# A recommender tower on one core: four column tiles of 32 behind the gathers, uniform small blocks, and masks from shifted floats

## The chip, the cores and the metric

The kernel runs on one core of a Trainium2 chip. The metric is the device time of one execution in microseconds (us). Times per instruction come from one profiled execution, which covers the same program. The engines are PE (TensorE), with its weight loads shown apart as PEld, DVE (VectorE), ACT (ScalarE), POOL (GpSimd) and SP (SyncE); DMA queues are issued from SP, ACT and POOL.

## The reference

For 512 samples, 26 embedding tables of 1,000 to 125,000 rows of 128 floats are looked up, one row a table. With the dense input they are 27 vectors of 128. All 351 dot products of two different vectors form `z`; the dense input is appended, and three layers follow (479 to 512 to 256 to 1).

```python
e = jnp.stack([tbl_0[ids[:, 0]], ..., tbl_25[ids[:, 25]]], axis=1)
combined = jnp.concatenate([e, dense_x[:, None, :]], axis=1)
z = jnp.einsum('bfd,bgd->bfg', combined, combined)[:, TRIU_I, TRIU_J]
h = jnp.concatenate([z, dense_x], axis=1)
h = jnp.maximum(h @ W_top1 + b_top1, 0.0)
h = jnp.maximum(h @ W_top2 + b_top2, 0.0)
y = h @ W_top3
```

## The kernel before

All is fp32. The tables are dealt with in two ways.

Sixteen tables are gathered: 64 indirect DMAs from POOL (L267), each of 128 rows, which is 8 samples of 16 features. They land in a ring of 24 buffers. The 64 gathers are grouped in 18 steps (`STEP_AT`): fifteen of four gathers (32 samples), then one of two, and two of one. For each step PE transposes the gathered rows (L466) into PSUM and ACT copies them into `emb` (L372). A gather waits until the step that used its buffer 24 gathers ago has been transposed.

Ten small tables (`ONEHOT`) are read whole. A table has 8 or 10 chunks of 128 rows, 86 in all. For each chunk DVE builds a mask of 128x512 (L293): the ids of the 512 samples, integers broadcast to all partitions, compared with the row number that each partition holds, which is read as a scalar per partition. ACT casts the table to a rounded part `high` (L363), DVE subtracts to get `low` (L302), for half a table at a time, and PE multiplies both with the mask (L451, L455) into one PSUM bank a table. ACT copies the bank to `emb` when the table is done (L367). Rings: 3 tables and id rows, 12 masks. SP loads ids and tables (L230, L236), and behind the last table the rest: the dense rows of `z`, the selection mask `second`, and the weights (L241 to L247). The dense input `x` itself is loaded in the middle (L238).

When all ten tables and `x` are in `emb`, the interactions begin (L481). A matmul takes two samples, 64 columns of weights, against 54 moving columns; the upper and lower half of PSUM's partitions take turns, so that two column tiles of 64 are in use. Half of the result is wanted, so DVE copies one half and overlays the other (L308, L310) into `merged`, and DVE and ACT spread `merged` into `z` by quadrant (the helper with L209), in pieces of 64 samples and, from sample 384 on, 32.

Layer 1 (L504) and layer 2 (L516) run on blocks of 192, 192 and 128 samples (`BLOCK_AT`). For the first two, weights of 128x128 are loaded and 192 columns stream. The last 128 samples go in four pieces of 32: the samples are the weights and `w1` streams (L541, four column tiles of 32), the result is turned round by a PE transpose (L553), copied again, and layers 2 and 3 follow (L560, L567).

PE, DVE and ACT each work through a fixed list. `jobs()` (L612) gives each job an engine, a time, its needs and an earliest start, and `plan()` (L680) takes the job that can start first, of equals the one with the longest path behind it. The transposes' earliest start comes from constants for the gathers' pace (L608). Where PE would be idle, the plan puts in matmuls on a blank tile (L576). At run time the engines keep to the list and wait for semaphores, so that a late transpose holds the matmuls behind it.

Of the kernel before, what the change touches and what calls it, by code (L numbers as in the profile page):

```python
# [26 lines left out]
HC_MAX = max(HC)  # L27
CHUNKS = [(e, c) for e in range(NH) for c in range(HC[e])]
# [9 lines left out]
PAIR = 2  # L38
# [3 lines left out]
CQ = 4  # L42
H1, H2 = 512, 256
C1, C2 = H1 // P, H2 // P
BLOCK_AT = [0, 192, 384, B]
BLOCKS = len(BLOCK_AT) - 1
BN = max(n - m for m, n in zip(BLOCK_AT[:-1], BLOCK_AT[1:-1]))
TAIL = B - BLOCK_AT[-2]
PIECE = PAD
PIECES = TAIL // PIECE  # L50
SPREAD_AT = list(range(0, BLOCK_AT[-2], 64)) + list(range(BLOCK_AT[-2], B + 1, PIECE))
SPREADS = len(SPREAD_AT) - 1
# [3 lines left out]
Z_RING = 3  # L56
WARM = 12
TABLE_RING = 3
MASK_RING = 12
# [26 lines left out]
def spreads_for(samples):  # L86

    return next(i + 1 for i in range(SPREADS) if SPREAD_AT[i + 1] >= samples)


def block_samples(n):
    return BLOCK_AT[n + 1] - BLOCK_AT[n]
# [6 lines left out]
def tower(nc, table, gather_ids, hot_tables, hot_ids, x_t, x_rows, second, w1, w2, b2, w3, out):  # L99
    with ExitStack() as ctx:  # L100
# [9 lines left out]
        ids_raw = sb("ids_raw", [P, 3, NGATHER], I32)  # L110
# [8 lines left out]
        chunk_row_i = sb("chunk_row_i", [P, len(set(HC)), HC_MAX], I32)  # L119
        chunk_row = sb("chunk_row", [P, len(set(HC)), HC_MAX], F32)  # L120
# [7 lines left out]
        merged = sb("merged", [P, B // GROUP, PAIR, MERGED], F32)  # L128
        second_sb = sb("second_sb", [P, GROUPS_MAX, PAIR, HALF], I32)
# [5 lines left out]
        h1 = sb("h1", [P, C1, BN], F32)  # L135
        h2 = sb("h2", [P, C2, BN], F32)
        tail_rows = sb("tail_rows", [P, PIECES, P], F32)
        h1_tail = sb("h1_tail", [P, C1, TAIL], F32)
        h2_tail = sb("h2_tail", [P, C2, TAIL], F32)
# [4 lines left out]
        p_1 = pb("p_1", [P, 2, 512], F32)  # L144
# [6 lines left out]
        x_in = sem("x_in")  # L151
        dense_in = sem("dense_in")
# [7 lines left out]
        chunk_row_ready = sem("chunk_row_ready")  # L160
        mask_ready = sem("mask_ready")
# [20 lines left out]
        tail_done = sem("tail_done")  # L182
        tail_rows_ready = sem("tail_rows_ready")
        tail_turned = sem("tail_turned")
        h1_tail_low_ready = sem("h1_tail_low_ready")
        h1_tail_high_ready = sem("h1_tail_high_ready")
        tail_l2_done = sem("tail_l2_done")
        tail_h2_ready = sem("tail_h2_ready")
        tail_l3_done = sem("tail_l3_done")
        tail_y_ready = sem("tail_y_ready")  # L190
        out_done = sem("out_done")
        N_DENSE = 10

        def step_columns(k, first, end):

            count = len(step_groups(k))
            return p_z[:, k % Z_RING, 0:count * PAIR * SLOTS].rearrange("p (g s c) -> p g s c", g=count, s=PAIR)[:, :, :, first:end]

        def step_merged(k, end):

            return merged[:, step_groups(k)[0]:step_groups(k).stop, :, 0:end]

        def copy_to_z(copy, i, s, signal):

            first, end = SPREAD_AT[i] // GROUP, SPREAD_AT[i + 1] // GROUP
            for j in range(4):
                dst = z[32 * j:32 * j + SLOTS, 0:columns(j), first * GROUP:end * GROUP]
                dst = dst.rearrange("p t (g s) -> p g t s", s=GROUP)
                last = copy(dst[:, :, :, s], merged[32 * s:32 * s + SLOTS, first:end, s % PAIR, j * CQ:j * CQ + columns(j)])  # L209
            last.then_inc(signal, 1)  # L210

# [3 lines left out]

        p_tail = [p_1[:, 0, 0:P]] * (PIECES - 1) + [p_t[:, STEPS % T_RING, 0:P]]
        p_turned = [p_1[:, 1, 0:P]] * (PIECES - 1) + [p_t[:, (STEPS - 1) % T_RING, 0:P]]
# [54 lines left out]
        def _(dve):  # L272
# [11 lines left out]
            def make_mask(e, h):  # L284

                if h == 0:
                    dve.wait_ge(hot_ids_in[e], 16)
# [501 lines left out]
```

## Time and profile before

| | us |
|---|---|
| the three runs | 121.90, 125.82 (median), 128.16 |
| the profiled execution's own time | 123.65 |
| its span | 121.8 |
| granted TensorE clock, mean of the span | 0.958 |
| PE busy | 102.1 |
| DVE busy | 84.5 |
| ACT busy | 61.5 |
| POOL busy | 79.0 |

The span reaches from the first to the last instruction in the trace. The own time of that execution is 1.85 us longer. Starts are counted from the span's start. An fp32 matmul stands in the trace as two passes, each with its own weight load, so counts of MATMUL are twice those of the code; a mask matmul has one pass for `high` and one for `low`.

### The profile page before, as it was taken

To read this page: it belongs to the slowest core of one execution; us is meant where nothing else is said; L and a number is where in the kernel's file an instruction comes from. 1 tells how busy PE (TensorE), PEld (TensorE's weight loads), DVE (VectorE), ACT (ScalarE), POOL (GpSimd) and SP (SyncE) were. 2 spreads that over 40 slices of the span, in tenths; PEclk is the share of its full clock that TensorE was granted. 3 is DMA by queue.
4 is the path that set the end of the run, shared out by engine and by line. 5 is a ranking of instruction groups with operands and counts; after the bars stand their busy time and mean duration, and the time that the engine had idled before them with its cause. 6 is when DMAs were issued, how large, how long until landed. Compare 5 with 4: busy or idle time off the path is not lost.

```text
span 121.8 us, 2682 instructions
## 1 busy us (share of the span) xinstructions
PE 102.1 (84%) x1029; PEld 82.1 (67%) x1030; DVE 84.5 (69%) x239; ACT 61.5 (51%) x148; POOL 79.0 (65%) x72
## 2 busy tenths in 40 slices
PE   6989869379999960299999599983999999999983
PEld 2346458268888840287887498873997999778760
DVE  5499999957999996048950089999788617289110
ACT  4224656350665836013132539994965737569332
POOL 2397988877879887778777686777777673000000
PEclk9999999968999999558999999999999999999999
DMA  3997777882777899941112121212212121000000
GB/s 85 241 360 237 236 207 180 309 259 96 164 244 283 170 278 219 365 134 43 46 27 65 43 69 44 67 46 59 57 43 65 48 63 44 5 0 0 5 0 1
DMA packets 6182, 14.94 MB, mean 123 GB/s; under 512 B 1765, under 2 KB 2021, under 8 KB 6027
## 3 DMA queue, kind: packets, MB, share of 16 engines
q1 hardware_dynamic: 3978, 10.32, 28.8%
q0 software_dynamic: 2048, 4.20, 11.9%
q10 hardware_dynamic: 144, 0.26, 0.6%
q8 instruction: 8, 0.13, 0.4%
q14 instruction: 4, 0.03, 0.1%
HBM read 14.77 MB, written 0.00 MB: 121 GB/s over the span
## 4 chain that ended last, share of the span: by engine, by line
PE 39%; POOL 34%; DMA 13%; issue 9%; DVE 2%; ACT 2%; DVEq 0%
POOL gathered L267 34%; DMA gathered<-in_table,row_ids 10%; PE p L504 9%; PE p L451 6%; PE p L455 6%; PE p L516 4%; PE p_z L481 4%; PE p_t L466 3%; DMA ids_raw<-in_gather_ids 3%; PE p_z L560 2%; PE p L541 2%; PE p L524 1%; PE p_t L541 1%; ACT z L209 1%; PE p_z L576 1%
## 5 line engine op out<-in xcount | busy, mean ns | idle before, releaser
L267 POOL DMA_INDIRECT gathered<-in_table,row_ids x64 | 78.1, 1221 | 22.2 <-issue 18.3
L293 DVE TENSOR_SCALAR mask<-hot_raw,chunk_row 128x512 fp32r<-128x512 int32 x86 | 36.8, 487 | 9.9 <-PE p L455 8.2
L451 PE MATMUL p<-mask,high 128*128 128x512 f32 x86 | 36.4, 424 | 0.0
L455 PE MATMUL p<-mask,low 128*128 128x512 f32 x86 | 35.6, 414 | 0.5 <-DVE low L302 0.4
L209 ACT COPY z<-merged 27x64 f32<-27x64 f32 (+1 forms) x80 | 21.5, 269 | 9.4 <-DVE merged L310 8.2
L466 PE MATMUL p_t<-identity,gathered 128*128 128x128 f32 x64 | 10.9, 297 | 14.4 <-DMA gathered<-in_table,row_ids 14.4
L455 PEld LDWEIGHTS p<-mask,low 128*128 128x128 f32 x86 | 17.3, 201 | 5.3 <-DVE low L302 1.8
L367 ACT COPY emb<-p 128x512 f32<-128x512 f32 x10 | 11.2, 1122 | 18.0 <-PE p L455 18.0
L451 PEld LDWEIGHTS p<-mask,high 128*128 128x128 f32 x86 | 17.5, 203 | 3.7
L466 PEld LDWEIGHTS p_t<-identity,gathered 128*128 128x128 f32 x64 | 7.9, 150 | 16.9 <-DMA gathered<-in_table,row_ids 14.1
L363 ACT CAST high<-tab 128x512 fp32r<-128x512 f32 (+1 forms) x20 | 12.2, 655 | 12.8 <-DMA tab<-in_hot_table 12.8
L209 DVE COPY z<-merged 27x64 f32<-27x64 f32 (+1 forms) x80 | 17.1, 214 | 1.3
L481 PEld LDWEIGHTS p_z<-emb 128*64 128x64 f32 x512 | 15.8, 138 | 2.7 <-issue 2.1
L481 PE MATMUL p_z<-emb 128*64 128x54 f32 x512 | 17.0, 223 | 0.7 <-DVE merged L310 0.4
L372 ACT COPY emb<-p_t 128x512 f32<-128x512 f32 (+2 forms) x18 | 9.5, 540 | 10.3 <-PE p_t L466 10.0
L302 DVE TENSOR_TENSOR low<-tab,high 128x512 fp32r<-128x512 f32 (+1 forms) x20 | 14.5, 725 | 0.0
L308 DVE COPY merged<-p_z 128x224 f32<-128x224 f32 (+2 forms) x18 | 6.5, 360 | 10.8 <-PE p_z L481 10.6
L504 PE MATMUL p<-z,w_sb 128*128 128x192 f32 x64 | 11.4, 331 | 0.0
L504 PEld LDWEIGHTS p<-z,w_sb 128*128 128x128 f32 x64 | 10.3, 190 | 0.2
L310 DVE COPY_PREDICATED merged<-second_sb,p_z 128x208 f32<-128x208 int32 (+2 forms) x18 | 6.9, 384 | 0.6
L516 PE MATMUL p<-h,w_sb 128*128 128x192 f32 x32 | 5.6, 329 | 0.0
L580 PE MATMUL p<-blank 128*128 128x512 bf16 x12 | 4.5, 550 | 1.2 <-DVE blank L273 1.2
(45 smaller groups left out, 45.0 us busy)
## 6 DMA issues: line engine op xcount, KB each, us to landing
tab<-in_hot_table SPq DMA_DIRECT2D x6, 512.0 KB, 5.2
hot_raw<-in_hot_ids SPq DMA_DIRECT2D x10, 256.0 KB, 4.6
tab<-in_hot_table SPq DMA_DIRECT2D x3, 640.0 KB, 5.6
gathered<-in_table,row_ids POOLq DMA_INDIRECT x64, 3.8
w_sb<-in_w SPq DMA_DIRECT2D x1, 1024.0 KB
w_sb<-in_w SPq DMA_DIRECT2D x1, 512.0 KB
tab<-in_hot_table ACTq DMA_DIRECT2D x1, 256.0 KB, 3.3
tab<-in_hot_table SPq DMA_DIRECT2D x1, 256.0 KB, 5.1
```

The source lines that it names most:

```text
L209: last = copy(dst[:, :, :, s], merged[32 * s:32 * s + SLOTS, first:end, s % PAIR, j * CQ:j * CQ + columns(j)])
L267: nc.gpsimd.indirect_dma_start(gathered[:, g % G_RING, :], None, table, bass.IndirectOffsetOnAxis(row_ids[:, g:g + 1], 0)).then_inc(gather ...
L293: nc.vector.tensor_scalar(mask[:, m % MASK_RING, :], hot_raw[:, e % TABLE_RING, :], chunk_row[:, size, c:c + 1], None, ALU.is_equal).then_ ...
L302: nc.vector.tensor_tensor(low[:, slot, half(e, h)], tab[:, slot, half(e, h)], high[:, slot, half(e, h)], ALU.subtract).then_inc(low_ready, 1)
L363: nc.scalar.copy(high[:, e % TABLE_RING, half(e, h)], tab[:, e % TABLE_RING, half(e, h)]).then_inc(high_ready, 1)
L367: nc.scalar.copy(emb[:, :, NG + e], p_1[:, e % 2, :]).then_inc(hot_copied, 1)
L451: nc.tensor.matmul(p_1[:, e % 2, :], high[:, slot, c * D:(c + 1) * D], mask[:, m % MASK_RING, :], start=(c == 0), stop=False)
L455: last = nc.tensor.matmul(p_1[:, e % 2, :], low[:, slot, c * D:(c + 1) * D], mask[:, m % MASK_RING, :], start=False, stop=(c == HC[e] - 1))
L466: last = nc.tensor.transpose(p_t[:, k % T_RING, i * P:(i + 1) * P], gathered[:, g % G_RING, :], identity[:])
L481: last = nc.tensor.matmul(p_z[64 * half:64 * half + 64, k % Z_RING, i * w:(i + 1) * w], emb[:, first:first + PAIR, :], emb[:, first:first ...
L504: last = nc.tensor.matmul(p_1[:, bank, at:at + block_samples(n)], w1_sb[:, t, c * P:(c + 1) * P], z[:, t, BLOCK_AT[n]:BLOCK_AT[n + 1]], st ...
L516: last = nc.tensor.matmul(p_2_of[n][m][:, 0:size], w2_sb[:, c, m * P:(m + 1) * P], h1[:, c, 0:size], start=(c == 0), stop=(c == C1 - 1))
```

## The change

- Interactions: one sample a matmul, 32 columns of weights and 27 moving columns, in turn on four column tiles of 32. `merged` and `second` lose the dimension of two.
- Blocks: seven of 64 samples and two of 32, each with its own spread, layers 1, 2 and 3. Layers 1 and 2 load weights of 32 columns and stream the block's samples, in turn on the four column tiles. `h1`, `h2` and layer 1's PSUM are rings of two. The old tail with its turned rows is gone. `y` is copied out of PSUM twice, for 256 samples each.
- Masks: for all tables but the first, ACT turns the ids into floats, `row - id`, and DVE compares these with the immediate `-c`. SP may load the next ids as soon as the shift has read them. The ring has 14 masks.
- Loads: `x` and all dense loads are issued behind the landing of the last table. `second` has a semaphore of its own.
- The ids of the gathers: row limits and offsets come as one column each, 66 columns of integers in place of 192.
- The plan: new constants for the gathers' pace (two, for before and after 50 us), new job times, blank matmuls placed where PE's gap begins.

```diff
-BLOCK_AT = [0, 192, 384, B]
+BLOCK_AT = list(range(0, B - 63, 64)) + [B - PAD, B]
...
+BN = 64
+Y_SAMPLES = 256
...
+L_RING = 2
-MASK_RING = 12
+MASK_RING = 14
...
-                if e >= TABLE_RING:
-                    sp.wait_ge(mask_ready, FIRST_CHUNK[e - TABLE_RING + 1])
+                if e == TABLE_RING:
+                    sp.wait_ge(mask_ready, FIRST_CHUNK[1])
+                if e > TABLE_RING:
+                    sp.wait_ge(hot_ids_ready, e - TABLE_RING)
...
-                if e == NH // 2:
-                    sp.dma_start(x_sb[:], x_t).then_inc(x_in, 16)
+            sp.wait_ge(tab_in[NH - 1], 16)
+            sp.dma_start(x_sb[:], x_t).then_inc(x_in, 16)
+            sp.dma_start(second_sb[:], second).then_inc(second_in, 16)
...
-            nc.vector.scalar_tensor_tensor(ids_clamped[:], ids_raw[:, 0, :], 0.0, ids_raw[:, 1, :], ALU.max, ALU.min).then_inc(ids_step, 1)
+            nc.vector.tensor_scalar(ids_clamped[:], ids_raw[:, 0:NGATHER], 0.0, ids_raw[:, NGATHER:NGATHER + 1],
+                                    ALU.max, ALU.min).then_inc(ids_step, 1)
...
+                    if e == 0:
+                        nc.vector.tensor_scalar(mask[:, m % MASK_RING, :], hot_raw[:, 0, :],
+                                                chunk_row[:, SIZES.index(HC[0]), c:c + 1], None, ALU.is_equal).then_inc(mask_ready, 1)
+                    else:
+                        nc.vector.tensor_scalar(mask[:, m % MASK_RING, :], hot_shifted[:, e % TABLE_RING, :],
+                                                float(-c), None, ALU.is_equal).then_inc(mask_ready, 1)
...
+            def shift_ids(e):
+
+                if e == 1:
+                    act.wait_ge(chunk_row_ready, 1)
+                act.wait_ge(hot_ids_in[e], 16)
+                if e >= TABLE_RING:
+                    act.wait_ge(mask_ready, FIRST_CHUNK[e - TABLE_RING + 1])
+                nc.scalar.activation(hot_shifted[:, e % TABLE_RING, :], hot_raw[:, e % TABLE_RING, :], ACT.Identity,
+                                     bias=chunk_row[:, SIZES.index(HC[e]), 0:1], scale=-1.0).then_inc(hot_ids_ready, 1)
...
-                w = PAIR * SLOTS
                 for i, g in enumerate(step_groups(k)):
-                    for half in range(2):
-                        first = g * GROUP + half * PAIR
-                        last = nc.tensor.matmul(p_z[64 * half:64 * half + 64, k % Z_RING, i * w:(i + 1) * w],
-                                                emb[:, first:first + PAIR, :], emb[:, first:first + PAIR, 0:SLOTS],
+                    for s in range(GROUP):
+                        last = nc.tensor.matmul(p_z[PAD * s:PAD * s + PAD, k % Z_RING, i * SLOTS:(i + 1) * SLOTS],
+                                                emb[:, g * GROUP + s, :], emb[:, g * GROUP + s, 0:SLOTS],
                                                 start=True, stop=True)
...
+            def layer1(n):
+
+                pe.wait_ge(z_low_copied, (n + 1) * len(LOW_QUADRANTS))
+                pe.wait_ge(z_high_copied, (n + 1) * len(HIGH_QUADRANTS))
+                if n == 0:
                     pe.wait_ge(dense_in, 16 * N_DENSE)
                     pe.wait_ge(hot_copied, NH)
+                if n >= L_RING:
+                    pe.wait_ge(h1_low_ready, n - L_RING + 1)
+                    pe.wait_ge(h1_high_ready, n - L_RING + 1)
+                for c in range(C1):
+                    for t in range(CQ):
+                        for i in range(0, P, PAD):
+                            last = nc.tensor.matmul(l1_columns(n, c, c + 1)[i:i + PAD, 0], w1_sb[:, t, c * P + i:c * P + i + PAD],
+                                                    z[:, t, BLOCK_AT[n]:BLOCK_AT[n + 1]], start=(t == 0), stop=(t == CQ - 1))
+                last.then_inc(l1_done, 1)
...
+                        for i in range(0, P, PAD):
+                            last = nc.tensor.matmul(l2_columns(n, m)[i:i + PAD], w2_sb[:, c, m * P + i:m * P + i + PAD],
+                                                    h1[:, n % L_RING, c, 0:block_samples(n)], start=(c == 0), stop=(c == C1 - 1))
...
-GATHER_AT, GATHER_STEP, GATHER_LANDS = 4.7, 1.33, 3.2
-HANDOVER = 0.12
+GATHER_AT, GATHER_STEP, GATHER_STEP_HOT, GATHER_LANDS = 4.4, 1.26, 1.42, 3.0
+HOT_UNTIL = 50.0
+HANDOVER = 0.15
```

## Rows read from the trace of the kernel before

**Rows 1.** The page, busy time and share of the span of each engine

```profile
PE 102.1 (84%) x1029; PEld 82.1 (67%) x1030; DVE 84.5 (69%) x239; ACT 61.5 (51%) x148; POOL 79.0 (65%) x72
```

**Rows 2.** The page, the chain that ended last, its shares by engine

```profile
PE 39%; POOL 34%; DMA 13%; issue 9%; DVE 2%; ACT 2%; DVEq 0%
```

**Rows 3.** Windows of the gathers alone (L267): stretch, length, busy (count), clock, DMA

```profile
4.61:48.76 44.15, 37.14 (x24) 0.96 0.79 231
...
63.55:101.93 38.38, 29.23 (x31) 1.00 0.20 55
```

**Rows 4.** Timeline of DVE: start, time of the group, instruction and count

```profile
6.09 1.68 DVE L293 TENSOR_SCALAR mask<-hot_raw,chunk_row 128x512 fp32r<-128x512 int32 x4 [1.67 <-DMA hot_raw<-in_hot_ids]
7.68 0.69 DVE L302 TENSOR_TENSOR low<-tab,high 128x512 fp32r<-128x512 f32 x1
8.28 1.67 DVE L293 TENSOR_SCALAR mask<-hot_raw,chunk_row 128x512 fp32r<-128x512 int32 x4
...
41.00 0.82 DVE L302 TENSOR_TENSOR low<-tab,high 128x640 fp32r<-128x640 f32 x1
```

**Rows 5.** Timeline of POOL, three gathers beside different masks

```profile
11.77 2.68 POOL L267 DMA_INDIRECT gathered<-in_table,row_ids  x1 [0.31 <-issue]
...
28.23 1.18 POOL L267 DMA_INDIRECT gathered<-in_table,row_ids  x1 [0.31 <-issue]
...
55.00 1.01 POOL L267 DMA_INDIRECT gathered<-in_table,row_ids  x1 [0.30 <-issue]
```

**Rows 6.** Windows of all engines: PE, PEld, DVE, ACT, POOL busy, clock, DMA

```profile
6.00:66.80 60.80, 49.63 (x212) 38.58 (x211) 48.10 (x106) 25.81 (x37) 50.43 (x35) 0.92 0.66 197
66.80:84.30 17.50, 13.36 (x368) 12.06 (x365) 13.06 (x47) 12.42 (x37) 13.23 (x15) 1.00 0.20 56
84.30:104.50 20.20, 19.86 (x199) 18.33 (x201) 13.59 (x50) 13.11 (x42) 13.36 (x15) 1.00 0.18 50
```

**Rows 7.** Groups by line and form: busy, mean ns of one, idle before

```profile
L481 PEld LDWEIGHTS p_z<-emb 128*64 128x64 f32 x512 | 15.8, 138 | 2.7 <-issue 2.1 <-DVE merged L310 0.5
L209 ACT COPY z<-merged 27x64 f32<-27x64 f32 x36 | 10.9, 304 | 4.0 <-DVE merged L310 3.3
L504 PEld LDWEIGHTS p<-z,w_sb 128*128 128x128 f32 x64 | 10.3, 190 | 0.2
L209 ACT COPY z<-merged 27x32 f32<-27x32 f32 x36 | 8.8, 245 | 5.3 <-DVE merged L310 4.9
L372 ACT COPY emb<-p_t 128x512 f32<-128x512 f32 x15 | 8.8, 586 | 10.3 <-PE p_t L466 10.0
L541 PEld LDWEIGHTS p<-w_sb,z 128*32 128x32 f32 x96 | 2.6, 109 | 0.7 <-issue 0.6
L403 ACT ACTIVATE h_tail<-p_z,b_sb 128x128 f32<-128x128 f32 x2 | 0.7, 367 | 1.8 <-PE p_z L560 1.8
```

**Rows 8.** The chain that ended last, in order of time: start, us, what

```profile
41.80 9.15 DMA gathered<-in_table,row_ids
...
81.02 3.26 DMA gathered<-in_table,row_ids
...
84.98 2.60 PE p L504 x16
```

**Rows 9.** Timeline of PE, the first interactions

```profile
69.08 6.90 PE L481 MATMUL p_z<-emb 128*64 128x54 f32 x224
```

**Rows 10.** Windows of 20 ns on the tail's layer 1 (L541): PE, PEld

```profile
104.61:104.63 0.02, 0.02 (x5) 0.02 (x5) 1.00 0.00 0
104.63:104.65 0.02, 0.02 (x8) 0.02 (x7) 1.00 0.00 0
```

**Rows 11.** Timeline of SP: the first and last dense loads, and the output

```profile
39.49 1.41 SPq L241 DMA_DIRECT2D z<-in_x_rows  x4
...
43.37 0.45 SPq L247 DMA_DIRECT2D b_sb<-in_b  x1
...
120.21 0.26 SPq L251 DMA_DIRECT2D out_y<-y  x1
```

**Rows 12.** DMA issues by line: size of one

```profile
w_sb<-in_w SPq DMA_DIRECT2D x1, 1024.0 KB
```

More of the change, by code:

```diff
@@ L406, in layer3_out @@
-            def layer3_out(n):
-                if n == BLOCKS - 1:
-                    act.wait_ge(tail_l3_done, 1)
-                else:
-                    act.wait_ge(l3_done, n + 1)
-                size = block_samples(n)
-                nc.scalar.copy(y[:, BLOCK_AT[n]:BLOCK_AT[n + 1]],
-                               p_2_of[n][0][0:1, 0:size]).then_inc(y_ready if n < BLOCKS - 1 else tail_y_ready, 1)
+                for m in range(C2):
+                    last = nc.scalar.activation(h2[:, n % L_RING, m, 0:block_samples(n)], l2_columns(n, m),
+                                                ACT.Relu, bias=b2_sb[:, m:m + 1])
@@ L415, in _, with y_out @@
+                last.then_inc(h2_ready, 1)
+            def y_out(i):
+                act.wait_ge(l3_done, last_block_of_y(i) + 1)
+                first, end = i * Y_SAMPLES, (i + 1) * Y_SAMPLES
+                nc.scalar.copy(y[:, first:end], l3_columns(first, end)).then_inc(y_ready, 1)
             for what, *i in ACT_ORDER:
+                if what == "shift":
+                    shift_ids(*i)
                 if what == "high":
@@ L564, in tail_layer3 @@
-            def tail_layer3():
-                for c in range(C2):
-                    pe.wait_ge(tail_h2_ready, c + 1)
-                    last = nc.tensor.matmul(p_2_of[-1][0][0:1, 0:TAIL], w3_sb[:, c:c + 1], h2_tail[:, c, :],
-                                            start=(c == 0), stop=(c == C2 - 1))
-                last.then_inc(tail_l3_done, 1)
             def fill(k, n):
@@ L642, in jobs @@
+        job(dve, 0.22 + 0.1 * n, [("interact", k)], "merge", k)
+    for n in range(BLOCKS):
+        size = block_samples(n)
+        merges = [("merge", steps_for(BLOCK_AT[n + 1]) - 1)]
         for s in LOW_QUADRANTS:
-            job(dve, 0.6 + 0.0225 * groups, merges, "spread", i, s)
+            job(dve, 0.69 + 0.0045 * size, merges, "spread", n, s)
         for s in HIGH_QUADRANTS:
-            job(act, 0.78 + 0.0245 * groups, merges, "spread_act", i, s)
-    def spread_done(samples):
-        i = spreads_for(samples) - 1
-        return [("spread", i, s) for s in LOW_QUADRANTS] + [("spread_act", i, s) for s in HIGH_QUADRANTS]
@@ L677, in jobs @@
+    for i in range(B // Y_SAMPLES):
+        job(act, 0.38, [("layer3", last_block_of_y(i))], "y_out", i)
     return out
@@ L706, in plan @@
             start = max([at, free[engine]] + [end[n] + (HANDOVER if todo[n][0] != engine else 0) for n in needs[key]])
-            this = (max(start, free[engine] + 0.05), -remaining(key), key)
+            this = (max(start, free[engine]), -remaining(key), key)
             if best is None or this < best:
@@ L737 @@
     first = np.array([sum(rows[:i]) for i in range(NG)], ids.dtype)
-    kinds = (ids[:, GATHERED], np.array(rows, ids.dtype) - 1, first)
-    gather_ids = np.stack([np.broadcast_to(v, (B, NG)).reshape(NGATHER, P).T for v in kinds], axis=1)
+    gather_ids = np.concatenate([ids[:, GATHERED].reshape(NGATHER, P).T] +
+                                [np.tile(v, P // NG)[:, None] for v in (np.array(rows, ids.dtype) - 1, first)], axis=1)
     hot_ids = ids[:, ONEHOT].T
```

284 lines of the change are left out of this document (83 added, 201 removed).

## The prediction

> **What bounds the kernel now.** I read the page's busy shares first: PE is busiest at 84%, no engine is full [rows 1]. The chain that ended last is shared between PE (39%) and POOL's gathers (34%) [rows 2], so two things have to be followed: how fast POOL issues its 64 gathers, and how much work PE still owes when they land.
>
> The gathers come in two speeds. From 63.55 to 101.93 us POOL starts 31 of them in 38.38 us, 1.24 us each (0.94 of work, 0.30 of issue). From 4.61 to 48.76 it starts 23 in 44.15 us (the view counts 24, one being under way at the edge), 1.92 us each [rows 3]. Undisturbed, 64 gathers take 64 x 0.94 + 63 x 0.30 = 79.1 us; they took 101.93 - 4.61 = 97.3. So 18.2 us were lost, and lost where VectorE builds its 86 masks: 0.21 us for each. It is not VectorE's load as such: after 66.8 it is busy 13.06 of 17.50 us while 15 gathers keep to 13.23 us of work [rows 6]. It is the row of masks back to back: four start 0.40 us apart (6.09 to 7.68), then a 0.60 us subtraction, then four more [rows 4], and a gather that meets them lasts up to 2.68 us instead of 0.94, while one that meets a mask with a pause around it lasts 1.18 or 1.01 [rows 5].
>
> The Trainium skill, page "SBUF — State Buffer", section "SBUF: two separate sides", says that a one-source VectorE operation in its two-port mode locks GpSimd out of the shared port, so that it can't write descriptors. The rows agree: 512 elements in 0.40 us is more than one element in each 1.02 ns, and these are the ones that hold POOL. By that rule a mask read from floats holds the port as one read from integers does; that is rival A below.
>
> PE: from 6 to 66.8 us it is busy 49.63 of 60.8 us [rows 6]. It stood 6.3 us for the gather issued at 41.80, which landed 9.15 us later, against 3.26 us for one issued in a quiet stretch [rows 8]: the dense loads went out from 39.49 to 43.8 [rows 11]. Only after 66.7 can the interactions start. What PE still owes then fills it to the end: 19.86 of 20.20 us from 84.3 to 104.5 [rows 6]. POOL is through at 101.93 and the span ends 19.9 us later, because PE is behind.
>
> **The work after the masks, on PE.** A pass of an fp32 matmul on 128 columns of weights and 192 moving columns takes 2.60/16 = 0.163 us [rows 8], 0.83 ns a column and a few ns. The interactions now (two tiles of 64 columns, 54 moving) take 6.90/224 = 30.8 ns a pass [rows 9], 61.6 ns in each of two tiles, though 54 columns stream in 45. What fits is the weight load: loads last 190, 138 and 109 ns for 128, 64 and 32 columns [rows 7], 0.85 ns a column over a constant, so 54 ns for 64, and some 5 ns between. I take, per tile, the longer of load and stream plus 5 ns. With four tiles of 32: interactions (27 moving columns) (27 + 5)/4 = 8.0 ns; layers 1 and 2 with 64 samples (53 + 5)/4 = 14.6 ns; with 32 samples 8.0 ns.
> Passes: 512 samples x 2 = 1024 for the interactions; 128 for layer 1 and 64 for layer 2 in each of 9 blocks (seven of 64, two of 32), 1728. Sum: 1024 x 8.0 = 8.2 us; layer 1 7 x 1.87 + 2 x 1.02 = 15.1; layer 2 half of that, 7.6; with transposes 4 and layer 3 some 2.7, 37.6 us. Bounds: all four tiles streaming with nothing between (5.6, 13.3 and 6.7 ns, 32 us in all) and the pace that two tiles have now (30.8 ns, 91.5 us). Near the low end, because instructions do start that closely: in the tail's layer 1, which runs in four tiles now, three more matmuls are under way at the end of a stretch of 20 ns than in the 20 ns before it (8 against 5) [rows 10].
> The Trainium skill, "TensorE: Matmul & The Clock Gate", section "Wait — 56ns, not 53.3ns?", puts a floor of some 25 ns on start-to-start times. By it, 2752 x 25 = 69 us would stand where I have 31, and the time would be about 134 us. The rows of 7 ns between starts of different tiles speak against it here; it gives the mechanism of rival C.
>
> **Masks and gathers.** A shift (ScalarE, 128x512, 9 times, about 0.59 us each as a copy of that size [rows 7], 5.3 us) is added to an engine busy 25.81 of 60.8 us there [rows 6]; it is hidden unless it comes late. A mask now takes an immediate in place of a scalar read per partition. Nothing in the trace shows that form. One element a cycle costs (0.82 - 0.69)/128 = 1.0 ns [rows 4], so 512 at one a cycle with the 0.09 us that is left of a 0.60 us subtraction is the upper bound, 0.60 us; at two a cycle it is 0.26 + 0.09 = 0.35 us, and no change is 0.40. I take 0.35. Then four masks and a subtraction take 4 x 0.35 + 0.60 = 2.0 us instead of 2.19, and PE's eight passes of 0.23 us plus its share of transposes also take 2.0. So VectorE stops being the slower one: about half of the masks will wait for PE singly, with a pause in which POOL gets in. A mask in a row costs POOL 0.21 x 0.35/0.40 = 0.19 us, a single one 0.02 to 0.06 (around 28 and 53 us four such masks made the gathers 0.24 and 0.07 us longer [rows 5]). Half and half: 86 x 0.11 = 10 us (bounds 2 and 18). The last gather ends at 4.6 + 79.1 + 10 = 93.7 us (85.7 to 102).
>
> **The dense loads** (11 issues of 0.33 to 0.6 us, one of them 1 MB [rows 12]) and x now leave behind the last table, some 43 to 49 us; SP has nothing behind them but the output. They no longer hold up tables, but gathers issued beside them land some 5 us late as at 41.80 [rows 8], and a transpose in PE's fixed order then blocks the matmuls behind it (bounds: 0 to 6.3 us of stall). Layer 1 and the first interaction wait for them, near 52 us; hidden if the masks last till then. PE's 86 x 2 x 0.23 = 39.6 us of masks, eight steps of transposes (3.5) and a stall of 4, from 6.5 on, put the end of the masks at about 54 us (50 to 62).
> Then PE owes 37.6 us: 91.6. ScalarE owes 7 x 8 x 0.304 + 16 x 0.245 = 20.9 us of spreading, 9 copies of 0.59 [rows 7] and some 27 evictions of about 0.27, 12.6: 87.5. Both are done before the last gather has landed (93.7 + 2.3). So POOL sets the end. The merges on VectorE halve in width; never on the path until the last.
>
> **The last stretch**, from the end of the last gather: landing 3.26 - 0.94 = 2.3; transpose, interaction 0.3 + 0.4; six copies and evictions, each at most 0.37 [rows 7], 1.7 taken; spread of the last block on ScalarE, 8 x 0.245 = 2.0; layers 1 to 3, 1.3 + 0.85 + 0.4 with the 0.27 that a last pass needs to drain; output 1.6 (from 120.21 to the end) [rows 11]; twelve handovers, 0.6. 11.4 us. The two layers' turning around of rows (the tail's transposes and second copies) go away with the old tail. Bounds: 11 to 14, if an older block's spread is still running on ScalarE.
> Span: 93.7 + 11.4 = 105.1. The execution's own time was 123.65 for a span of 121.8, so 107.0 us, 13.5% under that execution's 123.65. The three runs shown had 121.9 to 128.16, median 125.82, so my number leans on one near the low end.
>
> **Rivals.**
> A: POOL is held as much as now, so that the change doesn't do what its float masks seem to be for. They take what integer masks take or stand in as tight a row, POOL loses 18 us, the last gather ends at 101.9: span 113.4, time 115.3. For it: POOL never got between a row's masks for long. Against: VectorE's lead over PE. PE's gain alone makes this 8 us faster than before.
> B: the mask drops to one element a cycle, 0.60 us. VectorE then needs 86 x 0.60 + 20 subtractions (14 x 0.60, 6 x 0.73), 64.4 us, the masks end at 72, POOL is unhindered (84), and the debt of 37.6 us on PE less 3 for transposes made before, 107 plus 5 to the output: 112 span, 114 time. Against: both source and destination are as now.
> C, slower than before: four tiles don't issue faster than two. Each small pass costs 30.8 ns as the interactions do now, at PE from 54 us on: 2752 passes, 84.8 us, 54 + 84.8 + 6.7 + 3 = 148.5, time 150. It decides from (121.8 - 54 - 9.7)/2752 = 21 ns a pass. For it: no pass of a 32-column tile has fewer than 128 moving columns now. Against: [rows 10].
> D: PE or ScalarE is late after all (masks end at 62 behind late transposes): 62 + 37.6 + 8, time 109 to 112.
> E: nearly all masks are single: last gather 87, PE's debt then ends the run: time 101 to 103.
>
> **Chances.** Forecast (103 to 111) 0.54; A 0.22; D 0.08; B 0.05; E 0.07; C 0.04. Range 103 to 117: it takes in A, B and D and leaves out E's lower half and C. Two per cent is what a measurement of this kernel can tell from no change. Faster by more than that 0.94, same 0.02, slower 0.04.
>
> **What would show it.** The 86 masks at a spacing near 0.35 us where they are in a row, and many with a wait for PE before them; 23 gathers done well before 48.76 us; POOL's last one ending near 94; interaction of 32 samples (64 passes) near 0.5 us and layer 1 of 64 samples near 1.9; masks done on PE at 54; one step of waiting for a gather near 45 to 52; about 11 us from the last gather to the end, with little idle POOL before. I am wrong if layer 1 takes over 2.7 us a block (21 ns a pass), if the masks keep 0.40 us and no pauses, or if PE is still full to the end.

## The result and the profile after

The changed kernel takes 150.69 us (median of 4 runs, 150.66 to 150.85) against 124.73 us for the kernel before (4 runs, 121.9 to 128.16): a ratio of 1.228, 95% interval 1.213 to 1.243. Some executions of a kernel are some per cent slower than its fastest, so here and below ratios and their intervals compare only the runs within 1.5% of each kernel's fastest, while medians are of all its runs. The prediction was 107.0 us in a range of 103 to 117. It was wrong in sign. The profiled execution took 150.71 us with a span of 148.9.

The page of the kernel after: busy time of each engine (to rows 1), two of its DMA queues, the shares of the chain (to rows 2), and the groups of masks, layer 1, interactions and layer 2.

```profile
PE 108.1 (73%) x3057; PEld 86.4 (58%) x3059; DVE 75.2 (51%) x228; ACT 67.6 (45%) x161; POOL 73.6 (49%) x72
...
q8 instruction: 24, 0.39, 1.1%
...
PE 64%; issue 20%; DMA 7%; DVE 3%; ACT 3%; POOL 2%; DVEq 0%; ACTq 0%
...
L293 DVE TENSOR_SCALAR mask<-hot_shifted 128x512 fp32r<-128x512 f32 x78 | 29.5, 436 | 5.6 <-PE p L434 5.4
L476 PE MATMUL p<-z,w_sb 128*32 128x64 f32 (+1 forms) x1152 | 20.5, 229 | 10.0 <-issue 9.3
L458 PE MATMUL p_z<-emb 128*32 128x27 f32 x1024 | 16.5, 204 | 12.4 <-issue 11.0
...
L491 PE MATMUL p<-h,w_sb 128*32 128x64 f32 (+1 forms) x576 | 11.9, 231 | 4.4 <-issue 4.0
```

Three things are to be seen. POOL's share of the chain fell from 34% to 2% [rows 2], so the engine that I had setting the end sets nothing. PE went from 1029 matmuls to 3057 [rows 1], and a fifth of the chain is "issue", time in which PE waited for nothing that the profile shows. Each of the three groups with small tiles has such idle time ahead of it: 11.0, 9.3 and 4.0 us. And the queue of kind "instruction" moved 24 pieces, 0.39 MB. The page of the kernel before has there:

```profile
q8 instruction: 8, 0.13, 0.4%
```

Windows of the kernel after; columns as in rows 6:

```profile
6.00:66.80 60.80, 51.51 (x450) 40.61 (x449) 45.47 (x112) 34.05 (x54) 49.03 (x39) 0.92 0.63 200
66.80:84.30 17.50, 12.56 (x623) 11.00 (x625) 8.43 (x35) 9.19 (x30) 13.21 (x14) 0.71 0.22 57
84.30:104.50 20.20, 12.38 (x666) 10.60 (x658) 7.65 (x30) 6.42 (x21) 9.44 (x10) 1.00 0.15 40
104.50:148.90 44.40, 26.87 (x1325) 22.25 (x1326) 10.26 (x47) 15.79 (x55) 0.00 (x0) 0.87 0.02 4
```

PE is busy 12.38 of 20.20 us where it was busy 19.86 before [rows 6], and it is idle 17.5 us in the last window, when POOL has nothing left to do (its last gather ends at 96.64). No engine is full there.

Timeline of PE after, matmuls only: start, time of the group, instruction and count, idle time before it.

```profile
61.96 3.69 PE L458 MATMUL p_z<-emb 128*32 128x27 f32 x238 [0.67 <-ACT emb L362]
67.36 1.85 PE L458 MATMUL p_z<-emb 128*32 128x27 f32 x127 [1.72 <-issue]
71.30 1.42 PE L458 MATMUL p_z<-emb 128*32 128x27 f32 x83 [2.08 <-issue]
72.65 1.12 PE L445 MATMUL p_t<-identity,gathered 128*128 128x128 f32 x4
73.69 0.76 PE L458 MATMUL p_z<-emb 128*32 128x27 f32 x40
75.50 0.54 PE L458 MATMUL p_z<-emb 128*32 128x27 f32 x24 [1.05 <-issue]
75.84 2.97 PE L476 MATMUL p<-z,w_sb 128*32 128x64 f32 x103
79.16 0.69 PE L476 MATMUL p<-z,w_sb 128*32 128x64 f32 x25 [0.35 <-issue]
...
113.22 0.78 PE L458 MATMUL p_z<-emb 128*32 128x27 f32 x64
...
124.25 1.99 PE L476 MATMUL p<-z,w_sb 128*32 128x64 f32 x128 [0.26 <-issue]
```

Count the matmuls between two gaps: 127; 83 + 4 + 40 = 127; 24 + 103 = 127. Each has a weight load, which makes 254 instructions, and the waits that stand among them fill up to 256, whatever their kind. Counting matmuls, weight loads and waits of PE together from the start, the gaps stand behind number 961, 1217, 1473, 1729, 1985, 2241 and so on, 256 apart each time. The next block begins 3.94, 4.20 and 3.66 us after the last. Over 22 blocks the transfers on the instruction queue, 16,384 bytes each, start at a mean distance of 3.86 us (61.2, 65.2, 69.1, 73.1, 76.7, ... 146.1 us; single distances 3.26 to 5.51); the first two gaps above open as one starts, and PE goes on when it has landed and 1.2 to 1.5 us more have passed. 16,384 bytes for 256 instructions are 64 bytes for one.

The Trainium skill, page "Trainium Architecture — The Big Picture", section "The software stack", says that an instruction is lowered to 64 bytes. The trace agrees: 16,384 bytes per 256 records.

So PE gets 256 instructions in 3.86 us, 30 ns for a load with its matmul, once it has used up what was fetched ahead. From 66.80 on the windows count 5223 PE instructions: 5223/256 x 3.86 = 78.8 us, to 145.6 of 148.9.

### The profile page after: what moved, and what is told of

Read it like the earlier page. It is cut to its first block, busy times and chain, and to the rows that moved or that the text cites. A ratio compares the mean times of both kernels' runs of the same rounds, so it can differ in the third digit from the quotient of the medians.

```text
span 148.9 us, 6777 instructions
## 1 busy us (share of the span) xinstructions
PE 108.1 (73%) x3057; PEld 86.4 (58%) x3059; DVE 75.2 (51%) x228; ACT 67.6 (45%) x161; POOL 73.6 (49%) x72
## 3 DMA queue, kind: packets, MB, share of 16 engines
q0 software_dynamic: 2048, 4.20, 11.0%
## 4 chain that ended last, share of the span: by engine, by line
PE 64%; issue 20%; DMA 7%; DVE 3%; ACT 3%; POOL 2%; DVEq 0%; ACTq 0%
PE p L476 13%; PE p L430 13%; PE p L434 13%; PE p_z L458 10%; DMA gathered<-in_table,row_ids 7%; PE p L491 6%; PE p_t L445 6%; POOL gathered L261 2%; PE p_z L508 2%; DVE emb L268 1%; PE p L499 1%; ACT z L196 1%; ACT emb L362 1%; DVE h L318 0%; ACT h L386 0%
## 5 line engine op out<-in xcount | busy, mean ns | idle before, releaser
L261 POOL DMA_INDIRECT gathered<-in_table,row_ids x64 | 72.8, 1137 | 22.2 <-issue 18.3
L293 DVE TENSOR_SCALAR mask<-hot_shifted 128x512 fp32r<-128x512 f32 x78 | 29.5, 436 | 5.6 <-PE p L434 5.4
L476 PE MATMUL p<-z,w_sb 128*32 128x64 f32 (+1 forms) x1152 | 20.5, 229 | 10.0 <-issue 9.3
L458 PE MATMUL p_z<-emb 128*32 128x27 f32 x1024 | 16.5, 204 | 12.4 <-issue 11.0
L476 PEld LDWEIGHTS p<-z,w_sb 128*32 128x32 f32 x1152 | 18.1, 121 | 12.3 <-issue 12.2
L458 PEld LDWEIGHTS p_z<-emb 128*32 128x32 f32 x1024 | 13.9, 119 | 15.0 <-issue 12.9
L308 DVE COPY merged<-p_z 128x112 f32<-128x112 f32 (+2 forms) x18 | 4.7, 261 | 33.1 <-PE p_z L458 32.9
L318 DVE TENSOR_SCALAR h<-p 64x256 f32<-64x256 f32 (+1 forms) x9 | 3.5, 386 | 25.3 <-PE p L476 25.3
L491 PE MATMUL p<-h,w_sb 128*32 128x64 f32 (+1 forms) x576 | 11.9, 231 | 4.4 <-issue 4.0
L491 PEld LDWEIGHTS p<-h,w_sb 128*32 128x32 f32 x576 | 10.0, 122 | 5.5 <-issue 4.7
```

What stands on the lines that cost most here:

```text
L261: nc.gpsimd.indirect_dma_start(gathered[:, g % G_RING, :], None, table, bass.IndirectOffsetOnAxis(row_ids[:, g:g + 1], 0)).then_inc(gather ...
L293: nc.vector.tensor_scalar(mask[:, m % MASK_RING, :], hot_shifted[:, e % TABLE_RING, :], float(-c), None, ALU.is_equal).then_inc(mask_ready, 1)
L458: last = nc.tensor.matmul(p_z[PAD * s:PAD * s + PAD, k % Z_RING, i * SLOTS:(i + 1) * SLOTS], emb[:, g * GROUP + s, :], emb[:, g * GROUP + ...
L476: last = nc.tensor.matmul(l1_columns(n, c, c + 1)[i:i + PAD, 0], w1_sb[:, t, c * P + i:c * P + i + PAD], z[:, t, BLOCK_AT[n]:BLOCK_AT[n + ...
L491: last = nc.tensor.matmul(l2_columns(n, m)[i:i + PAD], w2_sb[:, c, m * P + i:m * P + i + PAD], h1[:, n % L_RING, c, 0:block_samples(n)], s ...
```

## The experiments

The theories. S: PE is short of instructions, 256 in 3.86 us, and what a small pass costs by itself does not matter. T, the rival (C of the prediction): each pass of a small tile costs some 27 ns by itself. L: rows of float masks shut POOL out of its port.

**a_waits.** 864 more instructions on PE, waits that are already fulfilled, one ahead of each matmul of the code in layers 1 and 2. Two waits in the code come out as one instruction: the trace has 866 instructions more.

```diff
                         for i in range(0, P, PAD):
+                            pe.wait_ge(blank_ready, 1)
+                            pe.wait_ge(blank_ready, 1)
                             last = nc.tensor.matmul(l1_columns(n, c, c + 1)[i:i + PAD, 0], ...
```

> The changed kernel with 864 more instructions on PE, waits that are long fulfilled, one ahead of each layer 1 and layer 2 matmul. Theory S (instruction supply): after the masks PE runs out of instructions every 256 of them, and a new block of 256 comes only each 3.86 us; 864 more are 3.4 blocks, 13 us, so about 162 to 164 us. Theory T (rival C of the prediction: the small pass itself is slow, whatever is fetched): a fulfilled wait costs PE little, under 5 us in all, 150 to 155 us.

209.77 us, a miss for both. A wait costs PE time itself: 59.1 us more for 864 waits, 68 ns each, net of the gaps that they filled. The window from 75 us on:

```profile
75.00:204.00 129.00, 126.51 (x2293) 115.84 (x2290) 19.72 (x83) 24.62 (x82) 16.19 (x18) 0.96 0.05 12
```

With PE that slow the gaps are gone (126.51 of 129.00 us busy), though the same instructions and the waits have to be fetched (27 pieces). That fits S, whose gaps need an engine that is faster than its supply. It does not yet show S.

**a_waits_early.** The control: 860 such wait instructions, but among the matmuls with masks, ahead of the small tiles.

```diff
+                    for _ in range(20):
+                        pe.wait_ge(blank_ready, 1)
                     nc.tensor.matmul(p_1[:, e % 2, :], high[:, slot, c * D:(c + 1) * D], mask[:, m % MASK_RING, :],
...
```

> The control: 860 fulfilled waits on PE, but among the mask matmuls, where a pass takes 0.23 us and a block of 256 instructions lasts over 5 us. S: the supply has room there, so within 2 us of the changed kernel, 149 to 153 us. If a wait costs time by itself, as T must say of the other run, this run is as much slower as that one.

200.87 us: 50 us more, 58 ns a wait, so S's 149 to 153 us is missed here too, and it is the wait itself that costs. The masks end on PE at 109.6 instead of 60.9, and what is left takes as long as in the kernel after (to 199.1, about 89 us against 88). The gaps are there again:

```profile
109.60:199.10 89.50, 56.89 (x2838) 47.28 (x2836) 27.43 (x117) 34.81 (x113) 11.32 (x12) 0.85 0.05 13
```

PE is idle for 32.6 of these 89.5 us. In the two runs it is the pace at which PE asks for instructions that makes or removes the gaps.

**a_narrow.** Layers 1 and 2 stream 8 columns instead of 64 or 32; the rest of their results is left out.

```diff
-    last = nc.tensor.matmul(l1_columns(n, c, c + 1)[i:i + PAD, 0], ..., z[:, t, BLOCK_AT[n]:BLOCK_AT[n + 1]], ...)
+    last = nc.tensor.matmul(l1_columns(n, c, c + 1)[i:i + PAD, 0, 0:8], ..., z[:, t, BLOCK_AT[n]:BLOCK_AT[n] + 8], ...)
...
```

> The changed kernel with 8 moving columns in each layer 1 and layer 2 matmul instead of 64 or 32 (the rest of these layers' results is left out); as many instructions. S: the gaps grow by what the passes shrink, within 3 us of the changed kernel, 147 to 151 us. A theory in which the stream of columns sets PE's pace (14.6 ns a pass of 64, 8 at least with few columns) says 1728 passes less some 6 ns, 10 us less: 140 us.

150.07 us: 0.6 us less for an eighth (or a quarter) of the columns, as S expected. The 10 us by which fewer columns were to shorten it didn't come. But the clock differed too; a window of this run:

```profile
68.00:122.60 54.60, 37.81 (x1733) 32.63 (x1733) 19.82 (x79) 22.25 (x71) 21.93 (x24) 0.50 0.13 33
```

The granted clock was 0.50, the 1.2 GHz level, for 54.6 us. A pass that is shorter in columns and slower in clock could come out alike, so this run alone doesn't rule out a pace set by the passes. The transfers of instructions started 3.89 us apart in the mean, as in the kernel after.

**a_inter64.** The kernel after with the interactions of before: two samples in one matmul of 64 weight columns, 512 passes fewer.

```diff
-                    for s in range(GROUP):
-                        last = nc.tensor.matmul(p_z[PAD * s:PAD * s + PAD, k % Z_RING, i * SLOTS:(i + 1) * SLOTS],
-                                                emb[:, g * GROUP + s, :], emb[:, g * GROUP + s, 0:SLOTS],
+                    for half in range(2):
+                        first = g * GROUP + half * PAIR
+                        last = nc.tensor.matmul(p_z[64 * half:64 * half + 64, k % Z_RING, i * w:(i + 1) * w],
+                                                emb[:, first:first + PAIR, :], emb[:, first:first + PAIR, 0:SLOTS],
...
```

> The changed kernel with the interactions of before (two samples a matmul, two column tiles): 512 passes and 1,024 PE instructions fewer, 4 blocks. S: 4 x 3.86 = 15 us less, 134 to 137 us. A theory by which late gathers or spreads set the end sees no gain, 149 to 151 us.

**a_blocks128.** The kernel after with layer blocks of 128, 128, 128, 64, 32 and 32 samples, some 576 passes fewer.

```diff
-BLOCK_AT = list(range(0, B - 63, 64)) + [B - PAD, B]
+BLOCK_AT = [0, 128, 256, 384, 448, 480, B]
...
-MASK_RING = 14
+MASK_RING = 12
```

> The changed kernel with layer blocks of 128, 128, 128, 64, 32, 32 instead of seven of 64 and two of 32 (12 masks, for room). The same columns stream through the same four tiles, in 1,152 passes instead of 1,728: 1,152 instructions, 4.5 blocks, fewer. S: 17 us less, 132 to 136 us. If the columns' stream sets the pace (the planner's view), no change: 149 to 152 us.

The two together, as time against instructions taken away:

| | PE instructions fewer | instruction pieces | by 3.86 us per 256 | measured |
|---|---|---|---|---|
| a_inter64 | 1024 | 20 (24) | 15.4 us | 14.2 us (136.54) |
| a_blocks128 | 1152 | 19 (24) | 17.4 us | 18.3 us (132.39) |

Both land in S's range. The interactions and the layers have little in common but the number of passes, and both give back 14 to 16 ns an instruction. A fixed price for each pass would come out close to that in these two, so they don't tell S from T by the time alone; the next run does. In a_inter64 an interaction of 32 samples takes 1.14 us in the trace against 0.78 in the kernel after, so the work itself is slower there and the kernel is 14 us faster:

```profile
92.42 1.14 PE L461 MATMUL p_z<-emb 128*64 128x54 f32 x32
```

**b_inter32.** From the other side: the kernel before, with nothing changed but its interactions, which go into four tiles (the diff of a_inter64 turned round).

> The kernel before with the changed interactions alone (512 passes more, 1,024 instructions). S: the burst of nine steps after the masks outruns the supply, 3.5 blocks in 13 us instead of 7; later steps of 64 passes stand among layer passes of 0.16 us, so there they run at their own 9 ns and save 0.5 us each: net within 4 us of before. T (27 ns for each small pass wherever it stands): 1,024 x 27 = 27.6 us instead of 15.8, 12 us slower than before. The prediction's own pace of 8 ns without a supply limit: 7 us faster.

125.73 us (median of 4, 123.81 to 127.41) against 123.68 (7 runs, 122.23 to 124.94). The lowest runs are 1.6 us apart (123.81 and 122.23). T's 12 us don't come, nor do the 7 us that my prediction had the same edit gain. The trace has the same gaps; first the queue on the page, then the timeline of PE:

```profile
q8 instruction: 12, 0.20, 0.6%
```

```profile
69.23 3.66 PE L479 MATMUL p_z<-emb 128*32 128x27 f32 x234
74.29 2.10 PE L479 MATMUL p_z<-emb 128*32 128x27 f32 x127 [1.40 <-issue]
78.52 2.02 PE L479 MATMUL p_z<-emb 128*32 128x27 f32 x127 [2.12 <-issue]
82.47 0.54 PE L479 MATMUL p_z<-emb 128*32 128x27 f32 x24 [1.93 <-issue]
```

1024 more instructions are 4 pieces more (12 against 8). 234 passes run through before the first gap, then 127 to a piece. In the older kernel passes of wide tiles follow (0.163 us each [rows 8]); PE uses up its instructions more slowly there, the last four distances between pieces are 5.1 to 7.4 us, and the gaps of the first rows don't come again. That is why the edit is nearly free there and dear in the kernel after, where nearly nothing wide is left.

**a_lean.** a_inter64 and a_blocks128 together, 2176 instructions fewer.

> Both savings of instructions in one: the changed kernel with the interactions of before (two samples, two tiles) and layer blocks of 128, 128, 128, 64, 32, 32 (12 masks). 2,176 PE instructions or 8.5 blocks of 256 fewer than the change. S: the two parts add, 14 + 18 = 32 us less, 118 us, unless another bound comes up on the way: the gathers' end at 96.6 plus 11.4 is 108, and PE's own work from 60.7 us is about 16 + 32 + 7 = 55 us, 116. So 116 to 121 us. Were the two savings of one kind of waiting that only one can take away, 128 us or more.

126.04 us (median of 4, 124.32 to 126.35) against 125.66 (7 runs, 121.12 to 126.63); ratio 1.026, interval 0.985 to 1.067: not told from no change, and a miss. Of 32.8 us by the rule, 24.7 came. Timeline of PE:

```profile
70.67 3.70 PE L479 MATMUL p<-z,w_sb 128*32 128x128 f32 x128
...
110.23 0.38 PE L479 MATMUL p<-z,w_sb 128*32 128x32 f32 x20 [1.71 <-issue]
...
117.44 0.58 PE L494 MATMUL p<-h,w_sb 128*32 128x32 f32 x42 [1.95 <-issue]
```

Gaps still open among the blocks of 32 and 64 samples at the end, where they cost in full; how much of the missing 8.1 us is theirs I haven't worked out. And the first row says why four tiles bring the layers nothing: (3.70 - 0.2)/128 = 27.3 ns for a pass of 32 weight columns on 128 samples, 109 ns for all 128 weight columns, 0.85 ns a sample. Before, one pass of 128 weight columns on 192 samples took 163 ns [rows 8], again 0.85 ns a sample. Splitting a full weight gives the same work in four times the instructions.

**a_intmasks.** The kernel after with all its masks from integers and a scalar per partition, as before; no shifts.

```diff
-nc.vector.tensor_scalar(mask[:, m % MASK_RING, :], hot_shifted[:, e % TABLE_RING, :], float(-c), None, ALU.is_equal)
+nc.vector.tensor_scalar(mask[:, m % MASK_RING, :], hot_raw[:, e % TABLE_RING, :],
+                        chunk_row[:, SIZES.index(HC[e]), c:c + 1], None, ALU.is_equal)
...
```

> The changed kernel with all masks made from integers with a scalar per partition, as before; no shifts. If rows of float masks with an immediate keep POOL out altogether until VectorE pauses (the 8.29 us gather), no gather here is longer than 2.7 us and PE does not stand 7 us at 12 us. Since the end is set by the supply after the masks, the time moves only with the end of the masks: 147 to 155 us. If the long gather has another cause it is here too.

152.03 us. First what the float masks do in the kernel after, in its timeline of DVE and POOL:

```profile
10.03 1.42 DVE L293 TENSOR_SCALAR mask<-hot_shifted 128x512 fp32r<-128x512 f32 x4
11.37 0.68 DVE L302 TENSOR_TENSOR low<-tab,high 128x512 fp32r<-128x512 f32 x1
11.97 1.43 DVE L293 TENSOR_SCALAR mask<-hot_shifted 128x512 fp32r<-128x512 f32 x4
...
15.86 0.76 DVE L293 TENSOR_SCALAR mask<-hot_shifted 128x512 fp32r<-128x512 f32 x2
...
7.35 1.49 POOL L261 DMA_INDIRECT gathered<-in_table,row_ids  x1 [0.30 <-issue]
9.14 8.29 POOL L261 DMA_INDIRECT gathered<-in_table,row_ids  x1 [0.30 <-issue]
```

A mask takes (11.37 - 10.03)/4 = 0.335 us where one of integers took 0.40 [rows 4], and one gather hangs from 9.14 to 17.43, while DVE goes from masks to subtraction to masks without a pause. With integer masks in the same place, timeline of POOL of a_intmasks:

```profile
9.12 2.67 POOL L261 DMA_INDIRECT gathered<-in_table,row_ids  x1 [0.30 <-issue]
12.10 1.88 POOL L261 DMA_INDIRECT gathered<-in_table,row_ids  x1 [0.31 <-issue]
```

No gather takes more than 3.08 us. But seven take about 1.9, so that the last one ends at 102.52 us instead of 96.64: float masks cost one long stand and are the cheaper form over the whole. The time moves by little over 1 us, because POOL isn't what ends this kernel.

The Trainium skill, page "SBUF — State Buffer", section "SBUF: two separate sides", calls the shared pair of ports an exclusive lock: whoever starts first holds it for the whole instruction, and the other is fully blocked. The trace agrees in part. No instruction of VectorE lasts over 0.7 us there, yet under float masks the gather hung for 8.29 us, so that the lock seems to have passed from one to the next; under integer masks gathers of 2.67 and 1.88 us got through rows of masks and subtractions without a pause. Whether it is the type or the immediate that makes the difference, no run here separates.

**b_masks.** The kernel before with the change's masks, shifts, loads, ids and plan, and its own matmuls and blocks; rings of 12 masks and 23 gather buffers. (The diff is that part of the change's.)

> The kernel before with the change's masks, shifted ids, loads behind the tables, id columns and gather pace in the plan, but its own matmuls and blocks (12 masks and 23 gather buffers, for room). PE has 2,100 instructions as before, so S sees few gaps. The masks end on PE near 61 instead of 67 us and what is owed from there is as before, 55 us, less what no longer waits: 114 to 120 us. If the masks' part is also to blame for the loss, it is over 125 us.

126.19, 124.41, 125.5 and 115.02 us against 122.32 (7 runs, 121.3 to 124.91). One lies in the expected 114 to 120 us, three near the 125 that was to speak against the masks: the times give no verdict, and what the run of 115.02 did, no trace shows. The profiled one (126.19), timeline of POOL:

```profile
10.27 15.00 POOL L273 DMA_INDIRECT gathered<-in_table,row_ids  x1 [0.30 <-issue]
25.58 0.95 POOL L273 DMA_INDIRECT gathered<-in_table,row_ids  x1 [0.30 <-issue]
```

Here POOL was shut out for 15 us, PE stood 8.5 us for that gather, and the masks end at 72 us.

**b_masks_open.** b_masks and one copy out of PSUM, of 256 elements, behind each subtraction from the second table on: by L, VectorE leaves the port for that long. One mask buffer fewer.

```diff
+                if e >= 1:
+                    dve.wait_ge(chunk_done, 1)
...
+                    nc.vector.tensor_copy(opening[:], p_2[:, 0:256]).then_inc(opened, 1)
```

> b_masks with a VectorE copy from PSUM (128x256, about 0.4 us, its result unused) behind each subtraction from the second table on, and 11 masks. Theory L (rows of float masks and subtractions hold the port that POOL's descriptor writing needs, without an opening): a source in PSUM doesn't take that port, so each half table gives POOL an opening: no gather over 4 us, PE stands under 3 us before 30 us, and all runs lie together, 113 to 121 us, though VectorE does 7 us more. If the long gather comes from DMA traffic or from the plan, it stays (8 to 15 us) and the time is 124 to 132 us.

117.07 us (median of 4: 121.69, 117.08, 117.06, 116.35) against 125.66: ratio 0.958, interval 0.941 to 0.975, though only two runs of the kernel before count in it. Three of its runs lie below every one of the 36 runs of the kernel before that were measured for this document (none under 121.12), so I take it as faster; all but one lie in the expected range. Timeline of DVE and POOL in the profiled execution (the one of 121.69):

```profile
10.76 1.42 DVE L307 TENSOR_SCALAR mask<-hot_shifted 128x512 fp32r<-128x512 f32 x4
12.10 0.68 DVE L316 TENSOR_TENSOR low<-tab,high 128x512 fp32r<-128x512 f32 x1
12.70 0.41 DVE L322 COPY opening<-p 128x256 f32<-128x256 f32 x1
...
14.97 0.41 DVE L322 COPY opening<-p 128x256 f32<-128x256 f32 x1
...
10.27 4.31 POOL L275 DMA_INDIRECT gathered<-in_table,row_ids  x1 [0.30 <-issue]
14.88 1.97 POOL L275 DMA_INDIRECT gathered<-in_table,row_ids  x1 [0.30 <-issue]
```

The gather that hung for 15 us gets through in 4.31 (4 were expected at most), ending at 14.58 just after a row of masks closes, and the next four in 1.97 each: one gather to each opening. The last gather ends at 95.94. That the openings let gathers through is seen here; what they are worth in time against b_masks isn't shown, as that kernel had a run of 115.02.

**b_loads.** The kernel before with the change's order of loads, ids and plan, and integer masks.

> The kernel before with the change's order of loads, id columns and gather pace in the plan, but integer masks with a scalar per partition. L: gathers of 1.9 and 2.7 us as before, none over 3.1, last gather near 102 us, masks on PE end near 65 us: 118 to 124 us, and less spread than b_masks had (115 to 126). If the loads behind the tables were what made b_masks uneven, this one is uneven too.

124.34 us (median of 4, 121.56 to 125.7) against 125.66 (from 121.12): no gain that this shows. No gather is over 2.7 us, as expected; the masks end at 70 us and not near 65. The last gather ends at 100.81, and PE stands 6.9 us for one issued at 47.20, beside the dense loads, as it stood 6.3 for the one at 41.80 [rows 8]. So the later loads don't make b_masks_open faster by themselves; what it has beyond them is the float masks with their openings.

**b_open_late.** b_masks_open with the dense loads held until the last mask is used.

```diff
+            sp.wait_ge(chunk_done, len(CHUNKS))
             for j in range(4):
                 n = columns(j)
                 sp.dma_start(z[...
```

> b_masks_open, with the dense rows of z and the weights issued only when PE is through with all masks (x and the selection mask go as before, behind the last table). In b_masks_open PE stood 5.4 us at 44.8 us for a gather that lay among these loads. If they were the cause, that stand is under 2 us, the masks end 3 to 5 us earlier and the time is 112 to 116 us; layer 1 starts near 84 us, so loads of 62 to 71 us don't hold it. If the stand had another cause, 116 to 118 us; if the loads hold layer 1 or the transposes of the burst, 117 us or more.

117.04 us (median of 6, 116.51 to 120.5) against 124.32 (11 runs, 121.25 to 127.54): ratio 0.959, interval 0.944 to 0.974. That is b_masks_open's time, so the expected gain over it didn't come. Yet the trace has lost the stand: PE stood 5.3 us from 45 on in b_masks_open's profile, here at most 0.22 us between the stand of 4.6 us at 12.5 and the end of the masks. But that profile is of the run of 121.69 us, and whether the three near 117 us had the stand isn't known. What ends the kernel now, windows of b_open_late, and behind them a row of its timeline of PE:

```profile
6.00:60.70 54.70, 48.43 (x214) 36.55 (x212) 49.10 (x124) 31.89 (x47) 43.65 (x37) 0.97 0.57 186
60.70:93.80 33.10, 30.32 (x528) 27.59 (x527) 24.70 (x85) 21.18 (x66) 25.17 (x27) 0.95 0.42 112
93.80:115.30 21.50, 18.46 (x284) 14.93 (x280) 9.66 (x44) 11.49 (x43) 0.00 (x0) 1.00 0.02 5
```

```profile
71.30 0.91 PE L515 MATMUL p_z<-emb 128*64 128x54 f32 x24 [1.83 <-issue]
```

POOL's last gather ends at 93.79, and 21.5 us of PE's work are still to do: PE's tiles are wide, and it is busy 30.32 of the 33.1 us before. Instructions are short only once, 1.83 us in the burst of interactions, behind number 961 as in the kernel after.

## Why the prediction was wrong

**What bounds the kernel now.** That masks in a row hold POOL back, and that PE owes work when they end, held: the last gather came at 96.64 instead of 101.93.

**The work after the masks, on PE: here it failed.** The sum was right about what a pass costs once its instructions are there, or nearly: a block of layer 1 with 64 samples takes 1.99 us (124.25) where 1.87 stood; 64 interactions take 0.78 us, some 9 ns a pass where 8.0 stood, though in long rows they take more (238 in 3.69 us, 15.5 ns; why isn't known). What it left out is that the 2752 passes are 5504 instructions, against 2059 of all kinds in the kernel before [rows 1], and that instructions come to PE at 3.86 us for 256. Where 37.6 us stood for everything after the masks, 88 us passed. Nothing in my sum had a term that grows with the count of instructions. The page of before had the sign of it, 8 pieces on the instruction queue for 2059 instructions of PE (8 x 256 is 2048), and I didn't read it.

**Rival C** gave 150 us, and 150.69 came, but its mechanism isn't what happened. C had each small pass cost 30.8 ns by itself; measured, passes run at 9 to 15 ns at the full clock and PE stands still every 256 instructions. The numbers meet by luck: 256 instructions in 3.86 us happen to be 30.2 ns a pair, and C's sum starts from masks that end at 54 us. They ended at 60.9, and from there C's own terms give a time of 157. The difference matters: by C the 512 further passes of b_inter32 would have cost 512 x 30.8 ns, 15.8 us, and they cost 2 by the medians, 1.6 by the lowest runs. I held the rows of 7 ns between starts [rows 10] against C. They were true, of a burst of 96 passes among wide ones, and don't say what 2752 in a row do. The lower bound of my sum, 32 us, adds up to 32.9 by its own terms, which changes nothing.

The Trainium skill, "TensorE: Matmul & The Clock Gate", section "Wait — 56ns, not 53.3ns?", puts a floor of about 25 ns under start-to-start. 64 passes in 0.78 us, 12 ns each with the last one's drain, lie under it in four tiles, so the measurement decides against it as a floor for such tiles.

**Masks and gathers.** 0.35 us a mask was taken, 0.335 measured; a gather alone stayed at 0.94 to 1.1 us; the last one came at 96.6 against 93.7, in its range. The mechanism missed a part: a mask in a row was to cost POOL 0.19 us. Rows of float masks cost it everything until the row breaks, 8.29 us in one piece, and 7.1 us of that reached PE, which stood for this gather. The chain after:

```profile
9.14 9.91 DMA gathered<-in_table,row_ids
19.19 1.09 PE p_t L445 x4
```

With it the masks ended on PE at 60.9 instead of 54 (in the bounds of 50 to 62). The stand cost twice: behind it the granted clock was 0.50 up to 24.8 us, and a pass of a mask took 0.43 us instead of 0.23 (from 20.50 to 24.34 nine of them), some 2 us more. Rival A, the whole lock, did not come: 27 gathers were under way by 48.76 us instead of 24 [rows 3].

**The dense loads.** The stall of 4 us that I put there did not show in the kernel after (no stand of PE over 1 us between 20 and 60 us); in b_loads it did, 6.9 us. B, D and E can't be judged by the time; 0.335 us a mask rules out B. **The last stretch**, 11.4 us from the last gather, was 52 us. 2651 of PE's instructions fall into its last 44.4 us, and at 3.86 us for 256 they account for 40.

## What to carry to other kernels

Count PE's instructions, a weight load and a matmul for each pass, beside its columns: where a kernel would issue more than some 66 a microsecond (256 in 3.86 us) over a long stretch, the stretch lasts as long as their fetching did here, and the profile shows it as "issue" ahead of PE at a steady distance and as pieces on the instruction queue. Split a weight into column tiles only where it is narrow to start with; a full one gains nothing and needs four times the instructions. Float masks without a pause on VectorE need an opening for POOL every few microseconds, and a short copy out of PSUM is one: with float masks, the later loads and these copies the kernel before takes 117.07 us, by the ratio 4.2% less, and b_open_late's 117.04 came out alike.

## What was not expected of the hardware

- PE's supply of instructions: 256 in 3.86 us, 16,384 bytes each time, the same after POOL had stopped (past 96.6 us). What sets the 3.86 us is open: the moving of one piece is little over a quarter of it (1.04 us in the mean). For the four pieces from 65.2 to 76.7 us, 1.2 to 1.5 us pass from the landing until PE goes on, and 1.2 to 1.8 more until the next piece starts.
- A wait instruction that is already fulfilled costs PE 58 ns among long matmuls and 68 ns among short ones, net of what it hides.
- The form of a mask decides how POOL fares: 8.29 and 15.00 us for a gather under float masks with an immediate, at most 3.08 under integer masks with a scalar per partition, in rows that are just as tight. Type and immediate changed together.
- The granted clock fell while PE stood between pieces: it was 1.00 up to the gap of 1.72 us, 0.73 in the mean from 67.36 to 71.30, and 0.50, the 1.2 GHz level, from 71.30 to 78.90. Layer 1 then took 29 ns a pass (103 in 2.97 us) instead of 14, and the gap behind it shrank to 0.35 us, so that the clock cost next to nothing here. PE worked 1.85, 3.15 and 3.3 us on the three blocks of 256 that began at 67.36, 71.30 and 75.50, and they lie 3.94, 4.20 and 3.66 us ahead of the next: the distance doesn't grow with the work.
